# Storing the gathered rows from another engine's DMA queue, and splitting the transfer of the lookup ids

### What is the reference?

```
e = stack([tbl_f[ids[:, f]] for f in range(39)])        # 256 x 39 x 16, gathered rows ("x0")
xk = e
for W, b in ((w0, b0), (w1, b1), (w2, b2)):             # W: 39 x fk x 128, fk = 39, 64, 64
    z = relu(einsum('bhd,bkd,hks->bsd', e, xk, W) + b)
    xk, direct = first 64 of s, last 64 of s            # layer 2: all 128 are direct
h = concat([sum over d of all direct parts, dense])     # 256 x 272
y = relu(relu(h @ W_top1 + b1) @ W_top2 + b2) @ W_top3
```

### What does the change do?

`store_x0` is issued by ACT: chunk 0 before the first `copy_x0`, chunk 1 after it, and from chunk 2 on inside the loop over the groups, at the second group of layer 2 between two chunks. SP keeps the read-backs. The ids go in two transfers, that of chunk 0 (5 of 80 columns) first, and GpSimd adds the offsets and issues the lookups in two steps. ACT waits for the first ids before it issues the weights.

```diff
@@ -192,7 +192,7 @@
         h2_ps = [b[:, 0:ROWS] for b in xk2]
         y_ps = z0[0:1, ROWS:2 * ROWS]
 
-        s_ids = sem("ids_loaded")
+        s_ids = [sem(f"ids_loaded{i}") for i in range(2)]
         s_rows = sem("table_rows_ready")
         s_w0 = sem("w0_loaded")
         s_stage = [sem(f"w_stage_loaded{i}") for i in range(PIECES)]
@@ -261,15 +261,8 @@
 
         @block.sync
         def _(sp):
-            sp.dma_start(ids_sb[:], ids).then_inc(s_ids, 16)
-
-            def store_x0(c):
-
-                sp.wait_ge(s_gather[c], 16 * LOOKUPS)
-                full, used = LOOKUPS - 1, RW * lookups(c)[-1][1]
-                for field, n0, n1, rows in ((0, 0, full, P), (0, full, LOOKUPS, used), (FIELDS, 0, AGAIN, P)):
-                    sp.dma_start(bass.AP(x0_rows, x0_at(c, field) + n0 * P * D, [[D, rows], [P * D, n1 - n0], [1, D]]),
-                                 emb[0:rows, LOOKUP0[c] + n0:LOOKUP0[c] + n1, :]).then_inc(s_x0[c % 2], 16)
+            for i, some in enumerate((slice(0, LOOKUPS), slice(LOOKUPS, N_LOOKUPS))):
+                sp.dma_start(ids_sb[:, :, some], ids[:, :, some]).then_inc(s_ids[i], 16)
 
             def wait_stored(c):
 
@@ -298,16 +291,12 @@
                                  bass.AP(x0_rows, x0_at(c, field * GT), [[0, HALF], [1, GT * W]])
                                  ).then_inc(s_xh[slot], 16)
 
-            store_x0(0)
             load_pair0(0)
             for part in range(PARTS):
                 load_xh(0, part)
-            store_x0(1)
             load_pair0(1)
             for part in range(PARTS):
                 load_xh(1, part)
-            store_x0(2)
-            store_x0(3)
 
             sp.wait_ge(s_wlow, PIECES)
             load_pair0(2)
@@ -318,8 +307,6 @@
             sp.dma_start(wt2_sb[:], wt2.rearrange("(k p) m -> p k m", p=P)).then_inc(s_top, 16)
             for c in range(3, CHUNKS):
                 load_pair0(c)
-                if c + 1 < CHUNKS:
-                    store_x0(c + 1)
                 for part in range(PARTS):
 
                     sp.wait_ge(s_prod, INDEX[Group(2, c - AHEAD, part)] + 1)
@@ -335,13 +322,14 @@
                                         bass.IndirectOffsetOnAxis(ap=rows_sb[:, at:at + 1], axis=0)
                                         ).then_inc(s_gather[at // LOOKUPS], 16)
 
-            pool.wait_ge(s_ids, 16)
-
-            pool.tensor_tensor(rows_sb[:], ids_sb[:, 0, :], ids_sb[:, 1, :], ALU.add).then_inc(s_rows, 1)
-            pool.wait_ge(s_rows, 1)
+            for i, some in enumerate((slice(0, LOOKUPS), slice(LOOKUPS, N_LOOKUPS))):
+                pool.wait_ge(s_ids[i], 16)
+
+                pool.tensor_tensor(rows_sb[:, some], ids_sb[:, 0, some], ids_sb[:, 1, some], ALU.add).then_inc(s_rows, 1)
+                pool.wait_ge(s_rows, i + 1)
+                for n in range(some.start, min(some.stop, GATHER_FIRST * LOOKUPS)):
+                    look_up(n)
             at = GATHER_FIRST * LOOKUPS
-            for n in range(at):
-                look_up(n)
             for s in range(len(SUBS)):
                 pool.wait_ge(s_high, s + 1)
                 if s >= LOWS:
@@ -354,6 +342,7 @@
 
         @block.scalar
         def _(act):
+            act.wait_ge(s_ids[0], 16)
             act.dma_start(w0_sb[0:ROWS0], w0_fwd).then_inc(s_w0, 16)
             act.dma_start(w0_swapped[0:ROWS0], w0_swp).then_inc(s_w0, 16)
 
@@ -406,7 +395,17 @@
                     act.wait_ge(s_red2, c - 1)
                 relu(direct2[:, c % 2, :], 2, c, 0, S).then_inc(s_z[2], 1)
 
+            def store_x0(c):
+
+                act.wait_ge(s_gather[c], 16 * LOOKUPS)
+                full, used = LOOKUPS - 1, RW * lookups(c)[-1][1]
+                for field, n0, n1, rows in ((0, 0, full, P), (0, full, LOOKUPS, used), (FIELDS, 0, AGAIN, P)):
+                    act.dma_start(bass.AP(x0_rows, x0_at(c, field) + n0 * P * D, [[D, rows], [P * D, n1 - n0], [1, D]]),
+                                 emb[0:rows, LOOKUP0[c] + n0:LOOKUP0[c] + n1, :]).then_inc(s_x0[c % 2], 16)
+
+            store_x0(0)
             copy_x0(0)
+            store_x0(1)
             for n, g in enumerate(GROUPS):
                 if g.layer:
                     s = SUB_OF[n]
@@ -419,6 +418,8 @@
                 for c in range(CHUNKS):
                     if c and n == first_of(0, c) - 3:
                         copy_x0(c)
+                    if c > 1 and n == first_of(0, c - 2) + 3:
+                        store_x0(c)
                     if n == min(last_of(0, c) + LAG, first_of(1, c) - 1):
                         activate0(c)
                     if n == min(last_of(1, c) + LAG + 2, first_of(2, c) - 1):
```

### Where does the old version spend its time?

How to read it: one execution, slowest core, us unless ns; L and a number is a source line. 1 busy time by engine, 2 the same in 40 slices (tenths; PEclk the granted TensorE clock), 3 DMA queues, 4 the chain that set the end, 5 groups by cost and what they waited for, 6 DMA issues and landing times.

```text
span 371.5 us, 5453 instructions; the slowest of 8 cores (365.5 to 371.5 us)
## 1 busy us (share of the span) xinstructions
PE 326.4 (88%) x1884; PEld 295.0 (79%) x1884; DVE 231.2 (62%) x198; ACT 154.6 (42%) x266; POOL 275.8 (74%) x213
## 2 busy tenths in 40 slices
PE   0065754979799999999999999999999999999997
PEld 0044543868699999999999999999999999999985
DVE  0402624186586868686868686868686886868510
ACT  1200313235272727272726263636363635454313
POOL 2874551539689898989898989898989693939630
PEclk9996796899899999999999999999999999999999
DMA  7679699699999999999899999898989899800000
GB/s 202 192 125 210 95 198 183 128 229 234 230 199 224 190 226 184 235 204 227 170 219 176 218 187 220 176 218 178 222 172 222 177 225 198 189 1 2 1 2 0
DMA packets 36562, 63.99 MB, mean 172 GB/s; under 512 B 21771, under 2 KB 25580, under 8 KB 36406
## 3 DMA queue, kind: packets, MB, share of 16 engines
q1 hardware_dynamic: 33106, 59.49, 75.5%
q10 hardware_dynamic: 868, 3.48, 3.0%
q0 software_dynamic: 2560, 0.66, 2.4%
HBM read 62.58 MB, written 1.03 MB: 171 GB/s over the span
## 4 chain that ended last, share of the span: by engine, by line
PE 73%; DMA 14%; SPq 9%; issue 1%; POOL 1%; DVE 0%; ACT 0%
PE z L526 15%; PE z L516 11%; PE z_odd L526 9%; PE z L533 8%; PE z_even L526 8%; DMA x_rows<-emb 7%; PE z_odd L533 5%; PE z_even L533 4%; PE z L545 4%; DMA pair<-x_rows 4%; SPq L297 4%; PE z_odd L545 2%; PE z_even L545 2%; SPq L286 2%; SPq L289 2%; DMA ids_sb<-in_ids_dram 2%
## 5 line engine op out<-in xcount | busy, mean ns | idle before, releaser
L350 POOL TENSOR_TENSOR low<-prod,high 128x768 fp32r<-128x768 f32 (+1 forms) x128 | 197.0, 1559 | 59.5 <-ACT high L418 58.6
L418 ACT ACTIVATE high<-prod 128x768 fp32r<-128x768 f32 (+1 forms) x128 | 91.0, 735 | 94.1 <-DVE prod L477 89.0
L477 DVE TENSOR_TENSOR prod<-xh,xk 128x1280 f32<-128x1280 f32 x64 | 92.0, 1482 | 34.2 <-ACT xk L371 28.0
L334 POOL DMA_INDIRECT emb<-in_table_dram,rows_sb x80 | 78.2, 977 | 14.8 <-issue 11.6
L526 PE MATMUL z<-prod,w_whole 128*128 128x256 f32 x320 | 81.6, 386 | 8.4 <-ACT direct L371 5.8
L516 PE MATMUL z<-prod,w_sb 117*128 117x256 f32 (+1 forms) x224 | 59.6, 411 | 13.6 <-DVE prod L477 7.7
L526 PEld LDWEIGHTS z<-prod,w_whole 128*128 128x128 f32 x320 | 56.9, 193 | 14.8 <-ACT direct L371 6.0
L477 DVE TENSOR_TENSOR prod<-pair,x_ps 117x1024 f32<-117x1024 f32 (+1 forms) x32 | 34.2, 1084 | 53.3 <-DMA pair<-x_rows 26.8
L516 PEld LDWEIGHTS z<-prod,w_sb 117*128 117x128 f32 (+1 forms) x224 | 44.0, 207 | 20.1 <-issue 14.5
L477 DVE TENSOR_TENSOR prod<-xh,xk_odd 128x1280 f32<-128x1280 f32 x32 | 46.3, 1483 | 14.7 <-POOL low L350 7.4
L533 PE MATMUL z<-high,w_high 128*128 128x256 f32 x160 | 53.9, 362 | 1.1 <-ACT high L418 1.1
(11 more groups left out here) (63 smaller groups left out, 290.4 us busy)
## 6 DMA issues: line engine op xcount, KB each, us to landing
xh<-x_rows SPq DMA_DIRECT2D x128, 320.0 KB
pair<-x_rows SPq DMA_DIRECT2D x48, 273.0 KB
x_three<-x_rows SPq DMA_DIRECT2D x48, 39.0 KB
xh<-in_w_dram ACTq DMA_DIRECT2D x2, 640.0 KB, 9.8
w_whole<-in_w_dram ACTq DMA_DIRECT2D x1, 1280.0 KB
emb<-in_table_dram,rows_sb POOLq DMA_INDIRECT x80, 8.2
wt_sb<-in_W_top_dram SPq DMA_DIRECT2D x2, 512.0 KB
x_rows<-emb SPq DMA_DIRECT2D x16, 32.0 KB
```

The lines of the kernel that those rows point to most:

```text
L334: pool.indirect_dma_start(emb[:, at, :], None, table, bass.IndirectOffsetOnAxis(ap=rows_sb[:, at:at + 1], axis=0)).then_inc(s_gather[at // ...
L350: pool.tensor_tensor(low_sub(s), prod_sub(s), high_sub(s).bitcast(F32), ALU.subtract).then_inc(s_low, 1)
L418: act.activation(high_sub(s), prod_sub(s), ACT.Copy).then_inc(s_high, 1)
L477: dve.tensor_tensor(prod_tiles(n), one, other.unsqueeze(1).broadcast_to([rows, many, W]), ALU.mult).then_inc(s_prod, 1)
```

### How long did it take before?

| what | value |
|---|---|
| three executions | 374.42 us median (371.43, 374.42, 424.53) |
| profiled execution, its own time | 373.29 us |
| its span on the slowest core (core 5) | 371.5 us; cores 365.5 to 371.5 us |
| PE (TensorE matmul) busy | 326.4 us, 88% of the span |
| POOL / DVE / ACT busy | 275.8 / 231.2 / 154.6 us |
| chain that ended last, by engine | PE 73%, DMA 14%, SP's queue 9% |
| in it, by line | DMA x_rows<-emb 7%, DMA pair<-x_rows 4%, SP's queue at L297 4% |
| bytes moved | 63.99 MB, mean 172 GB/s |
| GB/s in the first ten fortieths of the span | 202 192 125 210 95 198 183 128 229 234 |

### What did the forecast say?

TensorE was taken to bound the steady stage from about 98 us, read-backs waiting for stores the filling before it. From 374.4 us, minus 14 (stores, ids) plus 8 (issues on ACT) gave 368 us, between 359 and 377.

### Did it help?

Run time went up by 3.0%.

The changed kernel takes 385.31 us (median of 4 executions, 382.09 to 394.38) against 373.76 us for the kernel before (4 executions): 1.030 times as long, with a 95% interval of 1.020 to 1.041. Its profiled execution took 385.73 us, with a span of 383.9 us on the slowest core (core 3); the cores lie between 371.4 and 383.9 us, before between 365.5 and 371.5.

The account below looks back on a forecast made before the run.

Parts of the forecast that it names:

- the stores could go while the read-backs still run, and the filling stage would gain 13 us: Filling stage: stores of chunks 1 to 3 on ACT's queue; layer 0 of chunk 3 starts at 84 to 87, not 98.29.
- the 1 us for the ids: Start of the kernel: the earlier ids give about 1 us more, since the later weights hold ACT's first work back.
- the -14 of the sum: Filling stage: the gain of 13 us from the stores plus about 1 us from the earlier ids.
- The wait of 13.6 us: Filling stage: 13.56 and 13.65 us from issue to landing, as the store stands in SP's queue behind the earlier read-backs.
- the issues on ACT would stall TensorE by 0.6 to 1 us a chunk, 8 us in all: Steady stage: three issues between the relus and the next rounding stall TensorE in each of 12 chunks, plus 8 us.
- the strongest way to the slower side, 382 us: Steady stage: no issue hidden, ACT waits for late lookups, 1.7 us a chunk or more; slower by over 2%: 0.12.

### Why was the prediction wrong?

The forecast was 368 us, 2% faster or so; measured were 385.31 us against 373.76, 3% slower. The main cause: the stores, in packets of 64 bytes on ACT's queue, take turns one for one with the packets of about 4.1 KB that SP's read-backs have (529 against 529 in 10 us). So every second store lands some 22 us after its issue, and the loop from store to read-back to layer 0 to the next store but one takes 38.6 to 41.2 us where two chunks of TensorE work take 37.4. That is 9.5 of the 12.4 us by which the slowest core's span grew; 2.9 arose before, while the pipeline filled. With the stores moved alone the kernel took 387.36 us; with 368 of 1,008 packets of 64 bytes taken out of the stores it took 375.18 us. With the stores issued a chunk earlier, the packets the same, TensorE was busy for 99.91 of 100 us again in the steady stage (96.17 in the changed kernel), though that kernel took 381.55 us, because six of its issues in a row had held ACT for 12.05 us before.

**That the stores could go while the read-backs still run, and the filling stage would gain 13 us.** This is the step that failed; with the 1 us for the ids it was the -14 of the sum, and the runs show +2.9 in its place. It took "another queue" for "another path", and it never asked what the same stores do beside the read-backs of the steady stage. The stores were issued earlier than before (chunk 1 at 25.4 us in place of 27.6), but landed when they had landed: SP's next read-back came at 42.81 us in place of 42.56. The wait of 13.6 us that the trace before showed was put down to the place in the queue; it is the time that the DMA engines need for the 2.6 MB of read-backs ahead (12 us at the 216 GB/s that they moved from 30 to 40 us), and a store of 1,056 packets that takes turns with them is not through much sooner. For the later stores ACT's program order came on top: store 2 stands behind the copy that needs chunk 1's read-back. The chain of the changed kernel, filling stage:

```profile
43.62 3.33 DMA x_three<-x_rows
46.97 0.37 ACT x_ps L368
47.37 1.13 ACTq L403
48.53 16.50 DMA x_rows<-emb
```

So each of the stores 2 and 3 waited for the landing of the one before it, and stores 1 to 3 took 16 to 19 us. Layer 0 of chunk 3 began at 101.1 us, where 84 to 87 were forecast and 98.3 were measured before.

**That the issues on ACT would stall TensorE by 0.6 to 1 us a chunk, 8 us in all.** This term was wrong too. The issues ran beside ACT's work, as its timeline of the changed kernel shows:

```profile
184.47 0.92 ACTq L403 DMA_DIRECT2D x_rows<-emb  x2
184.92 0.47 ACT L360 ACTIVATE direct<-z,small_sb 64x256 f32<-64x256 f32 x1
185.41 0.55 ACTq L403 DMA_DIRECT2D x_rows<-emb  x1
185.42 0.89 ACT L360 ACTIVATE xk<-z,small_sb 64x256 f32<-64x256 f32 x2
186.33 0.47 ACT L360 ACTIVATE direct<-z,small_sb 64x256 f32<-64x256 f32 x1
186.82 0.84 ACT L417 ACTIVATE high<-prod 128x768 fp32r<-128x768 f32 x1
```

Two issues go while the relu before them still runs, the third while the next one does, and the rounding follows the relus at once. TensorE's waits for this rounding are 5.4 us in all, in 3 waits, all before 95 us, and not 8 us spread over 12 chunks. What it waits for is VectorE's product of layer 0 (16.5 us in 9 waits, 7.7 in 3 before), which waits for the pair tiles, which wait for the store. The 9.5 us lost in the steady stage are near the 8 us of the forecast by accident: the sign and the size of this stage were foreseen, its cause was not.

**That ACT would wait for late lookups, as the strongest way to the slower side, 382 us.** The time came close; the mechanism was not seen. Some stores were indeed issued just as their lookups landed (chunk 8 at 164.8 us), but there ACT's next activations followed with gaps of 0.03 us at most: it cost nothing.

**That the earlier ids would give about 1 us.** With the ids and the weights alone the kernel took 374.15 us against 373.32, and the first store was issued at 15.7 to 18.3 us on the eight cores where it was at 16.4 to 17.0: nothing that can be measured.

Open: what the 2.9 us up to chunk 4 are made of, why the kernel with 368 packets fewer a store is still 0.7% over the kernel before, and why the same 1,056 packets took 15 us with the stores a chunk earlier where they take about 21 in the changed kernel. None of these was taken apart by a run. Every second landing was long on every core, but the cores differ in how much it cost them (371.4 to 383.9 us); what decides that for a core was not tried either.

### What carries over to other kernels?

A second queue was no faster way here for a transfer of many small packets: beside a queue of large packets it got about one turn for each, so what counted was its packets and not its 0.06 MB. An estimate from the traces: 1,056 packets are 66 for each of 16 engines, and a packet of SP's queue held an engine for 0.31 us (654 packets in 89.5% of 14 us on 16 engines), together 20 us, where 18.8 to 22.1 were measured for the slow stores. Before such a transfer is moved, count its packets against those that it will meet, and ask in which loop its landing stands; in the queue of the large transfers, ahead of the bulk, it went in one burst here (median of 3.9 us from issue to landing with the ids and weights changed alone). Where the chain after a change turns from the bottleneck engine to a transfer that comes again every second chunk, measure the loop's length against the work of as many chunks.

### What did the runs show that I had not expected?

- One packet for one: 529 against 529 packets from 30 to 40 us, though they differ 64-fold in bytes.
- A store of 1,056 packets that does not stand beside a full queue goes in about 2 us (1,005 packets of SP's queue from 200 to 202 us before; 1,264 of ACT's from 166 to 168 us after); among read-backs it takes some 22 us from issue to landing.
- The slow landing does not hit every store: it falls on every second one, because SP, released by it, issues the read-backs of two chunks in a row and so fills its queue for the next.
- Issues on ACT's queue mostly run beside ACT's activations (0.92 us of two issues under running relus), but in the kernel with the stores a chunk earlier six in a row held ACT for 12.05 us and TensorE with it for 11.9.
